# First attention: scores as 64x64 tiles of dense q, one bank per head

### What is the reference?

```python
scores = jnp.einsum('bhqd,bhkd->bhqk', q, k) * scale
pos = jnp.arange(Tx)
dist = pos[None, :] - pos[:, None]
scores = scores + slopes[:, None, None] * dist[None, :, :].astype(jnp.float32)
causal = dist > 0
causal = causal | (dist < -WINDOW)
scores = jnp.where(causal[None, None], neg_inf, scores)
weights = jax.nn.softmax(scores.astype(jnp.float32), axis=-1).astype(x.dtype)
out = jnp.einsum('bhqk,bhkd->bhqd', weights, v)
```

### What was edited?

q is kept dense in `q_dense`, and the scores are 64x64 tiles. Both heads of a pair now have a bank each, which every group uses. A 128-row score tile is two neighbouring blocks of one head. ACT evacuates the first half of q and DVE the second, all 128 rows each. The bias has an entry for every head and one more for the first tile, and the two kinds of rows that no stage reads as rows (SA and CA) are no longer stored in `mod_rows`.

```diff
-        nbias = K.sb("nbias", [P, PAIRS, P], ctx=st)
+        nbias = K.sb("nbias", [P, 2, H0, P], ctx=st)
-        qbd = K.sb("q_bd", [P, 2, NBLK, P], ctx=st)
+        qd = K.sb("q_dense", [P, 2, T], ctx=st)
...
                             pe.wait_ge(a_out, out_count(h, 3))
-                            pe.wait_ge(q_out, 2 * h + 2)
-                        if g >= 2:
-                            pe.wait_ge(biased, g - 1)
-                        for i in range(4):
-                            j = 4 * r + i
-                            m = nc.tensor.matmul(sp_[g % 2][:, i, :], qbd[:, h % 2, j, :],
-                                                 kk[:, h % 2, BLK * j:BLK * j + P], start=True, stop=True)
+                            pe.wait_ge(q_out, h + 1)
+                        if g >= 1:
+                            pe.wait_ge(biased, g)
+                        for i in range(2):
+                            for a, c in ((0, 0), (1, 1), (0, 1), (1, 0)):
+                                j = 4 * r + 2 * i + c
+                                d = slice(a * HD0, (a + 1) * HD0)
+                                m = nc.tensor.matmul(sp_[a][c * BLK:(c + 1) * BLK, i, :],
+                                                     qd[d, h % 2, j * BLK:(j + 1) * BLK],
+                                                     kk[d, h % 2, BLK * j:BLK * j + P], start=True, stop=True)
                         m.then_inc(s_mm, 1)
...
                                 m = nc.tensor.matmul(op[a * BLK:(a + 1) * BLK, i, :], src[:, a * HD0:(a + 1) * HD0],
-                                                     pt[:, k % 2, i, a * BLK:(a + 1) * BLK], start=True, stop=True)
+                                                     pt[:, k % 2, 2 * a + i // 2, i % 2 * BLK:(i % 2 + 1) * BLK],
+                                                     start=True, stop=True)
...
-                    if u < 2:
-                        r = nc.scalar.activation(
-                            qbd[0:BLK, h % 2, half * 8:half * 8 + 8, 0:BLK],
-                            pj[n % 2][0:BLK, :].rearrange("p (j q) -> p j q", q=BLK), ACT.Copy,
-                            scale=qs[0:BLK, h % PAIRS:h % PAIRS + 1])
+                    if u == 0:
+                        r = nc.scalar.activation(qd[:, h % 2, 0:CH], pj[n % 2][:], ACT.Copy,
+                                                 scale=qs[:, h % PAIRS:h % PAIRS + 1])
...
                     h, u = units[n]
-                    if u not in (0, 1):
+                    if u != 1:
                         return
                     dve.wait_ge(p_mm, n + 1)
-                    if u == 0 and h >= 2:
+                    if h >= 2:
                         dve.wait_ge(s_mm, GRP * (h - 1))
-                    v.tensor_scalar(qbd[BLK:P, h % 2, u * 8:u * 8 + 8, BLK:P],
-                                    pj[n % 2][BLK:P, :].rearrange("p (j q) -> p j q", q=BLK),
-                                    qs[BLK:P, h % PAIRS:h % PAIRS + 1], None, ALU.mult).then_inc(q_out, 1)
+                    v.tensor_scalar(qd[:, h % 2, CH:T], pj[n % 2][:], qs[:, h % PAIRS:h % PAIRS + 1], None, ALU.mult
+                                    ).then_inc(q_out, 1)
...
                         for i in range(4):
-                            own = slice(BLK if 4 * r + i == 0 else 0, P)
-                            q = v.tensor_tensor_reduce(sb_[:, g % 2, i, own], sp_[g % 2][:, i, own],
-                                                       nbias[:, h % PAIRS, own], 1.0, 3e38, ALU.add, ALU.min,
-                                                       mn[:, g % 4, i:i + 1])
+                            a, pair = divmod(i, 2)
+                            q = v.tensor_tensor_reduce(sb_[:, g % 2, i, :], sp_[a][:, pair, :],
+                                                       nbias[:, int(r > 0 or pair > 0), 2 * (h % PAIRS) + a, :], 1.0,
+                                                       3e38, ALU.add, ALU.min, mn[:, g % 4, i:i + 1])
                         q.then_inc(biased, 1)
...
-        K.mod_rows = K.sb("mod_rows", [P, 2, B, 6, D])
+        K.mod_rows = K.sb("mod_rows", [P, 2, B, ROW_KINDS, D])
```

More of the change, by code:

```diff
@@ L65 @@
 SA, CA, GA, SB, CB, GB = range(6)
+ROW_KINDS = GB - GA + 1
 def bc(ap, axis, n):
@@ L227, in modulate @@
                     h = hat[:, b * TPB:(b + 1) * TPB, :]
-                    nc.vector.tensor_tensor(h, h, bc(K.mod_rows[:, layer, b, scale, :], 1, TPB), ALU.mult
+                    nc.vector.tensor_tensor(h, h, bc(K.mod_rows[:, layer, b, scale - GA, :], 1, TPB), ALU.mult
                                             ).then_inc(scaled, 1)
@@ L231, in modulate @@
                     nc.vector.tensor_tensor(K.nat[:, b * TPB:(b + 1) * TPB, :], h,
-                                            bc(K.mod_rows[:, layer, b, shift, :], 1, TPB), ALU.add
+                                            bc(K.mod_rows[:, layer, b, shift - GA, :], 1, TPB), ALU.add
                                             ).then_inc(shifted, 1)
@@ L281, in start_stage @@
 def start_stage(nc, K, A, gram):
-    rows_dram = nc.dram_tensor("mod_rows_dram", [2 * B * 6 * D], F32, kind="Internal").ap()
+    rows_dram = nc.dram_tensor("mod_rows_dram", [2 * B * ROW_KINDS * D], F32, kind="Internal").ap()
     with ExitStack() as st:
@@ L324, in _ @@
                 sp.wait_ge(row_chain, 5)
-                sp.dma_start(rows_dram.rearrange("(l b n) -> b l n", l=2, b=B), rows[:]).then_inc(rows_stored, 16)
+                sp.dma_start(rows_dram.rearrange("(l b n) -> b l n", l=2, b=B), rows[:, :, GA * D:]).then_inc(rows_stored, 16)
                 sp.wait_ge(rows_stored, 16)
@@ L596, in fill @@
         def fill(pool):
-            for n, dst in enumerate((qbd[:].rearrange("p a b c -> p (a b c)"), kk[:, :, 0:BLK], vs[0:BLK, :, 0, :])):
+            for n, dst in enumerate((kk[:, :, 0:BLK], vs[0:BLK, :, 0, :])):
                 nc.gpsimd.memset(dst, 0.0).then_inc(filled, 1)
@@ L633, in window_attention_stage @@
         (h_in, p_mm, a_out, q_out, v_sh0, v_sh1, s_mm, biased, exped, rsum, normed, turned, pt_out, pv_mm, o_out,
-         wo_mm, wo_gated, x_added, prob_set, scaled, shifted) = K.sems(
+         wo_mm, wo_gated, x_added, scaled, shifted) = K.sems(
             st, "win", "h_in", "proj_mm", "act_out", "q_out", "v_shift_even", "v_shift_odd", "score_mm", "biased",
-            "exp", "rsum", "normed", "turned", "probsT_out", "pv_mm", "o_out", "wo_mm", "wo_gated", "x_added", "probs_set",
+            "exp", "rsum", "normed", "turned", "probsT_out", "pv_mm", "o_out", "wo_mm", "wo_gated", "x_added",
             "scaled", "shifted")
@@ L660, in out_count @@
         def out_count(h, u):
-            return place[h, u] + 1
+            return place[h, u] + 1 - sum(x == 1 for _, x in units[:place[h, u]])
         def routed_at(g):
@@ L681, in route @@
                     elif what == "logits":
-                        pe.wait_ge(a_out, place[b, "turn1"] + 1)
+                        pe.wait_ge(a_out, out_count(b, "turn1"))
                         M.wait_router(pe)
@@ L702, in project @@
                         hh, uu = units[n - 2]
-                        pe.wait_ge(a_out, n - 1)
-                        if uu in (0, 1):
-                            pe.wait_ge(q_out, 2 * hh + uu + 1)
+                        if uu == 1:
+                            pe.wait_ge(q_out, hh + 1)
+                        else:
+                            pe.wait_ge(a_out, out_count(hh, uu))
                     if isinstance(u, str):
@@ L810, in evacuate @@
                         return
+                    if u == 1:
+                        return
                     half = u % 2
@@ L862, in _ @@
                         act.wait_ge(biased, g + 1)
-                        if g == 0:
-                            act.wait_ge(prob_set, 1)
                         if g >= 3:
@@ L867, in _ @@
                         for i in range(4):
-                            own = slice(BLK if g % GRP == 0 and i == 0 else 0, P)
-                            r = nc.scalar.activation(pr[:, g % 3, i, own], sb_[:, g % 2, i, own], ACT.Exp, scale=-1.0,
+                            r = nc.scalar.activation(pr[:, g % 3, i, :], sb_[:, g % 2, i, :], ACT.Exp, scale=-1.0,
                                                      bias=mn[:, g % 4, i:i + 1], accum_out=sm[:, g % 4, i:i + 1])
@@ L886, in evacuate @@
                     h, u = units[n]
-                    if u not in (0, 1):
+                    if u != 1:
                         return
                     dve.wait_ge(p_mm, n + 1)
-                    if u == 0 and h >= 2:
+                    if h >= 2:
                         dve.wait_ge(s_mm, GRP * (h - 1))
-                    v.tensor_scalar(qbd[BLK:P, h % 2, u * 8:u * 8 + 8, BLK:P],
-                                    pj[n % 2][BLK:P, :].rearrange("p (j q) -> p j q", q=BLK),
-                                    qs[BLK:P, h % PAIRS:h % PAIRS + 1], None, ALU.mult).then_inc(q_out, 1)
```

(28 more changed lines are left out.)

### What does the profiler show before the change?

How to read it: one execution, slowest core, us unless ns; L and a number is a source line. 1 busy time by engine, 2 the same in 40 slices (tenths; PEclk the granted TensorE clock), 3 DMA queues, 4 the chain that set the end, 5 groups by cost and what they waited for, 6 DMA issues and landing times. The chain is left out here.

```text
span 2056.4 us, 34421 instructions
## 1 busy us (share of the span) xinstructions
PE 1579.5 (77%) x11512; PEld 917.7 (45%) x11512; DVE 1339.0 (65%) x3318; ACT 1135.7 (55%) x2965; POOL 550.2 (27%) x615
## 2 busy tenths in 40 slices
PE   6799999999991699245999999999999735424910
PEld 3478777777771699221222222222222234323910
DVE  5655656656564322267999999999999287842523
ACT  3366766666651344142688888888888733111300
POOL 2133323524526400571001001001000020372056
PEclk9799999999995799666899999999999967556965
DMA  5144311211101676142000000000000000013832
GB/s 191 39 156 156 107 30 36 54 28 43 42 21 37 203 234 205 52 122 83 23 21 26 18 26 18 27 18 26 19 25 2 1 0 6 21 45 124 253 91 72
DMA packets 86203, 138.99 MB, mean 68 GB/s; under 512 B 18084, under 2 KB 57252, under 8 KB 85900
## 3 DMA queue, kind: packets, MB, share of 16 engines
q1 hardware_dynamic: 62860, 92.08, 15.2%
q0 software_dynamic: 11936, 34.49, 5.1%
q10 hardware_dynamic: 11232, 10.23, 1.4%
HBM read 75.51 MB, written 45.11 MB: 59 GB/s over the span
## 5 line engine op out<-in xcount | busy, mean ns | idle before, releaser
L2062 DVE TENSOR_REDUCE q_max<-s_ps 128x1 f32<-128x1024 f32 x512 | 598.2, 1219 | 14.0 <-PE s_ps L1953 6.8
L2043 ACT ACTIVATE probs<-s_ps 128x512 f32<-128x512 f32 x1024 | 535.5, 603 | 124.5 <-PE s_ps L1974 124.3
L1953 PE MATMUL s_ps<-k_stack,q_stack 64*128 64x512 bf16 x1024 | 351.2, 397 | 16.9 <-PEq L96 8.5
L1974 PE MATMUL s_ps<-q_stack,k_stack 64*128 64x512 bf16 x1024 | 319.5, 384 | 20.2 <-ACT probs L2043 15.8
L1988 PE MATMUL o_ps<-probs,v_aug 128*32 128x512 f32 x2048 | 273.6, 606 | 0.7 <-ACT probs L2043 0.7
L1974 PEld LDWEIGHTS s_ps<-q_stack,k_stack 64*128 64x128 bf16 x1024 | 78.6, 94 | 333.9 <-ACT probs L2043 281.9
L989 POOL TENSOR_TENSOR probs<-probs,p_rsum 128x512 f32<-128x512 f32 x128 | 132.9, 1038 | 325.8 <-DVE p_rsum L966 325.1
L869 ACT ACTIVATE probs<-s_biased,s_min 128x128 f32<-128x128 f32 (+1 forms) x512 | 197.7, 391 | 37.0 <-DVE s_min L960 35.6
L734 PE MATMUL score_ps<-k_pad,q_bd 128*128 128x128 f32 x1024 | 146.7, 287 | 0.0
L960 DVE CUSTOM_DVE_ANT_0 s_biased<-score_ps,nbias 128x128 f32<-128x128 f32 (+1 forms) x512 | 115.8, 282 | 41.8 <-PE score_ps L734 40.6
L1580 POOL CAST neg_max_parts<-neg_max 16x128 bf16<-16x128 f32 x32 | 9.0, 281 | 474.7 <-DVE neg_max L2070 474.7
(11 more groups left out here) (315 smaller groups left out, 2824.5 us busy)
## 6 DMA issues: line engine op xcount, KB each, us to landing
moe0b_wblock<-in_L_ffn_blocks SPq DMA_DIRECT2D x39, 578.0 KB, 3.9
moe_rows<-zero_rows POOLq DMA_DIRECT2D x18, 960.0 KB, 4.4
moe1b_wblock<-in_L_ffn_blocks SPq DMA_DIRECT2D x39, 256.0 KB, 3.5
v_shift<-v_tiles SPq DMA_DIRECT2D x32, 256.0 KB, 3.1
v_shift<-v_tiles SPq DMA_DIRECT2D x32, 224.0 KB, 3.6
qk_parts_dram<-qk_parts SPq DMA_DIRECT2D x16, 384.0 KB, 2.7
q_stack<-qk_parts_dram SPq DMA_DIRECT2D x192, 32.0 KB
k_stack<-qk_parts_dram SPq DMA_DIRECT2D x192, 32.0 KB
```

The costliest lines, as they stand in the source:

```text
L1953: mm = nc.tensor.matmul(s1[u % 2][:, c * CH:(c + 1) * CH], qs[head_rows(m), quad % 4, j, qt * P:(qt + 1) * P], ks[head_rows(m), quad % 4, ...
L1974: nc.tensor.matmul(bank_of("exp", 4 * k + pos)[:], ks[head_rows(m), quad % 4, j, kt * P:(kt + 1) * P], qs[head_rows(m), quad % 4, j, half ...
L2043: nc.scalar.activation(pr[:, k % 2, HEADS[pos], :], bank_of("exp", n)[:], ACT.Exp).then_inc(sm["exp"], 1)
L2062: v.tensor_reduce(mx[:, h % 4, col:col + 1], s1[u % 2][:], AX.X, ALU.max).then_inc(sm["maxed"], 1)
```

### How long did it take before?

| | us |
|---|---|
| median of 3 runs (2058.57 to 2060.20) | 2059.87 |
| span of the profiled execution | 2056.4 |
| stretch 150 to 300: busy PE, DVE, ACT, POOL | 145.89, 86.19, 103.22, 52.22 |
| stretch 300 to 450: busy PE, DVE, ACT, POOL | 144.16, 92.32, 101.19, 59.82 |
| stretch 450 to 600: busy PE, DVE, ACT, POOL | 144.98, 96.87, 101.28, 61.41 |
| granted clock in these three | 0.99, 1.00, 0.99 |
| product of scores (L734), all 1024 records | busy 146.7, mean 287 ns |

### Faster or slower?

The kernel needs nearly the same time, 0.17% less.

The changed kernel takes 2056.06 us (median of 20 runs, 2053.39 to 2058.22), the kernel before 2059.56 us (20 runs). The ratio is 0.9983, with a 95% interval of 0.9977 to 0.9990: faster by 3.5 us, within 0.2% and clear of noise. The profiled execution has a span of 2054.1 us.

What follows compares the result with a forecast made beforehand. TensorE was taken to bound the first attention, so only its time and new waits count: 2060 + 27 of waits - 5 of shorter bursts = 2082 us. Likeliest 2080 us, range 2031 to 2094.

Steps and rivals of the forecast that it cites:

- What bounds the stage: First attention: TensorE sets the pace, busy 144 to 146 us of every 150; DVE and ACT have room.
- the other case that the prediction worked out, four tiles streaming together: Score bursts, strongest rival: all four quadrants stream together, burst about 0.57 us, 54 us saved less 27 of waits: 2033 us.
- The burst: Score products of a group: only neighbouring tiles' records overlap, 0.9 to 1.0 us against 0.99, saving at most 10 us.
- the narrower view: Score products: in program order only one tile's second record overlaps the next tile's first, so the burst stays.
- A third case, wholly serial tiles: Score bursts: tiles run one after another without overlap, some 2170 us, held unlikely.
- The wait: Scores wait for all four biased tiles of the group before: about 0.78 us where q is projected, 24 us in all.
- 3 us came on top from routing: DVE's routing steps may add 3 us to the new waits of the scores.
- The sum: Whole kernel: 2060 + 27 - 5 = 2082 us.
- The rest: ACT and DVE evacuations of q, smaller modulation rows and the larger bias load: off the path or counted as nothing.

### Why was the prediction wrong, and where it was right?

**The measured outcome and its cause.** The change makes a steady pair of heads take 15.85 us instead of 15.84, since its two effects cancel. The score burst of a group falls from 0.99 to 0.60 us, worth 0.7 us in a pair after all that it costs elsewhere, and a new wait of the scores for the biased tiles of the group before takes 0.70 us in the first group of each pair. With that wait nearly taken out (DVE biases before it evacuates q) the changed kernel takes 2033.2 us and not 2056.1. Of the 3.5 us that are left as gain, some 2 are the clock's in the profiled executions: before, the granted clock fell to 0.50 (1.2 GHz) in two pairs with routing work, at about 1.0 us each, and in the changed kernel it did not. The prediction had no such term.

**What bounds the stage: right in the main, one place missed.** The prediction held that DVE and ACT have room, so that only TensorE's time and its new waits count. That fits three of a pair's four groups. In the fourth a chain through ACT sets the pace (v's copy, four exponentials, the copy of `oT`), 3.31 us from one group's products with v to the next group's in both kernels, though ACT is busy only 96 to 103 us of 150. It hid the shorter burst there: the fourth group went from 5.19 to 5.28 us. In the other case that the prediction worked out, four tiles streaming together, it counted the gain of 0.42 us in all 128 groups.

**The burst: wrong, and this step decided the forecast.** A float32 product leaves two records in the trace, so the eight score products of a group leave 16. The prediction held that "in program order I expect only the second record of one tile to overlap the first of the next", for a burst of 0.9 to 1.0 us and next to no gain. It is 0.60 us. With the same 16 records confined to two tiles it was 1.02 us, with one 1.89 us, and with four records in a row on each tile 0.62 us. So four tiles stream together, and the order does not matter. The Trainium skill says in TensorEngine Tiling (Array Packing), under Key Properties, that different tiles can load weights and multiply in parallel; by that rule the four 64x64 tiles of a burst run together, and the traces agree with 0.60 us for four tiles, 1.02 for two and 1.89 for one. The evidence offered for the narrower view, 0.12 us for four records of the products with v, fits both views, as these products use only two tiles: it could not tell them apart.

**The other case, four tiles together: right on the burst, too large on the gain.** The prediction's strongest rival put the burst at 0.57 us (0.60 measured), but the gain at 54 us. With DVE biasing before it evacuates q in both kernels, so that hardly a wait for biased tiles is left, the tiles bring 2052.7 - 2033.2 = 19.5 us. A burst saves 0.39 us, or 0.29 in the first group, and not 0.42. The unit behind it grows by 0.10 us after small tiles (q and k from 1.72 to 1.82, v from 0.89 to 0.99). The fourth group gives nothing. The Trainium skill says in TensorEngine Tiling (Array Packing), under Key Properties, that a change of tiling mode drains the engine. The 0.10 us agree with some such cost, and so does the kernel before, whose 128x128 burst took 0.99 us behind 64-column products and 0.89 behind 128-column ones; no run here shows what the 0.10 us consist of. A third case, wholly serial tiles at some 2170 us, was rightly held unlikely; with all products on one tile the kernel took 2190.2 us.

**The wait: right in mechanism and in its size in a pair, too large in sum.** The scores now wait for the biased tiles of the group just before, and 0.78 us was expected for it in every pair's first group. It was 0.77 us when the kernel before got the tighter wait alone and 0.70 in the changed kernel, where DVE is through 1.79 us after the projection of q and not 1.86. Forecast at 27 us in all, the wait alone cost 19.5 us (2078.1 against 2058.6). No 3 us came on top from routing: of three pairs with routing work one kept its 19.67 us, since the idle time at the router's transposes fell from 6.3 to 2.1 us over the three, and two became 1.0 us shorter, since the clock did not fall there.

**The sum.** 27 us of waits less a gain of 5 us by the bursts gave 2082 us, slower than before. (The gain was bounded by "at most 10 us"; its own 0.1 us in 128 groups would be 12.8, which changes little.) Measured, the wait alone is +19.5 us, and the tiles with that wait in place are -22.0 us (2056.1 against 2078.1). So of the 26 us between 2082 and 2056.1, 17 are the gain of the bursts put at 5 us and 7.5 the wait put at 27. Two terms of nearly one size decide the sign here. The measured time lies between the prediction's two cases, 2082 and 2033 us, because the terms cancel and by neither account as it stood.

**The rest.** Evacuations of q, the smaller rows and the larger bias load were counted as nothing. The traces show no wait on these evacuations among the large ones of TensorE, and a start of the stage some 0.3 to 1.1 us earlier.

### What carries over to other kernels?

When products become smaller tiles on TensorE, count the streaming time of all records as if one tile took them, divide it by the tiles that run at once, and add what the next full-size unit pays for the switch. If a buffer per group becomes a buffer per head, the double buffering is gone: look at once for the group in which the reader has something else queued before it reads, and put the read first. Then ask, group by group, whether another engine's chain already spans the time that is saved, since only groups without one give it back. Before a difference of a microsecond gets a cause, read the granted clock of the stretch in both kernels.

### What did the hardware show beyond that?

Sixteen float32 records of 64x64 tiles with 128 columns took 0.60, 1.02 and 1.89 us with four, two and one tile in use, at a granted clock of 1.00 (2.4 GHz) in the stretches of the changed kernel. Four tiles in two banks, two of them always with the same output partitions, did not disturb each other's pace. The two tiles of the narrower run shared their rows; two tiles with rows of their own were not run. Issuing twice in a row to each tile cost 0.02 us. A less busy TensorE (135 of 150 us in place of 144) kept the full granted clock, while in the kernel before it fell to 0.50 in two pairs of heads, each time just after TensorE had idled 2.1 us, and stayed at 1.00 in another pair after the same idle time.
